# A graph network on one core: bias and relu inside VectorE's product, the last-edge mask on the reciprocals, flags by TensorE, a 16-bit rank row

## The chip, the cores and the metric

The kernel runs on one core of a Trainium2 chip. The metric is the device time of one execution in microseconds, as the median of several runs. The engines are TensorE (PE in the profile, its weight loads PEld), VectorE (DVE), ScalarE (ACT), GpSimd (POOL) and SyncE (SP), which here only issues transfers. Durations in the profile are in us unless ns is written beside them.

## The reference

50000 nodes with 128 features, 12500 edges sorted by destination. Four blocks follow each other, each on a layer norm and relu of the running x, and each adds its result to x:

```python
def gatv2_layer(x, src, dst, edge_attr, Wl, Wr, We, att, b):      # block 1: three of these, relu between them
    xl, xr = (x @ Wl).reshape(-1, H, C), (x @ Wr).reshape(-1, H, C)
    ea = (edge_attr @ We).reshape(-1, H, C)
    xj = xl[src]
    e = leaky_relu(xj + xr[dst] + ea, 0.2)
    logits = einsum('ehc,hc->eh', e, att)
    m = segment_max(logits, dst)
    ex = exp(logits - m[dst])
    denom = segment_sum(ex, dst)
    out = segment_sum(ex / (denom[dst] + 1e-16) * xj, dst)
    return out + b
```

Block 2 is a graph convolution with self loops, block 3 three sparse products along the edges (the hops), block 4 eight convolutions gated by a softmax. Only the nodes that have edges need the edge work, so the kernel keeps rows per edge: where a node has several incoming edges, the last of them carries the node's value.

## The kernel before

The program is a list of stages (`phase`, line 44). Each is a block in which every engine has its own instruction stream, written out by hand, and the streams meet only at semaphores; a barrier of all engines ends each stage. So a stage starts when the one before has stored its last result. Edges go in 25 chunks of 500 (`CH`), as 4 tiles of 125 rows (`T`, `P`), and a stage's loads use 5 buffers in turn (`SLOTS`). `chunk_steps` (line 397) runs a stage's body once per step, with `stage(d)` the chunk that came in d steps earlier; the first ten steps are written out and the rest loop.

The stages that the change touches, in their order:

- `ranks` (line 192) finds for each edge how many earlier edges have the same key. For each of 100 tiles and both keys VectorE compares a row of the numbers 0 to 511, `K.iota`, with the tile's column values (lines 285 and 287), which gives 0/1 matrices in bf16; TensorE sums them into counts and looks counts up, GpSimd makes a transposed comparison (line 331), and VectorE takes two dot products per key (`dot`, lines 295 and 301).
- `flags` (line 424), at `flags_d`, spreads two 0/1 columns of the edge records, "first edge of its node" and "not the last edge", along all 128 partitions: VectorE multiplies the identity with the column, TensorE sums it with ones, ScalarE copies the result to `K.nstart` and `K.nlast`. `start_form` (line 837) then turns `K.nstart` into the bounds -1e30 and +1e30 in one pass.
- `gat` (line 517), three times, is the attention layer, with features along partitions and edges along columns. Per chunk GpSimd gathers rows, TensorE transposes and multiplies them, VectorE scans the maximum (line 787), ScalarE takes two exponentials, and VectorE scans the sums `den` and `num` (lines 822 and 824). TensorE spreads the reciprocal `rden` to `ps_r`, and VectorE's product `o` = `num` x `ps_r` (line 772) is the layer's output ahead of the bias. ScalarE adds the bias and takes the relu twice (lines 700 and 701), once into `ht`, which TensorE transposes for the store, and once into `K.hd`, which stays in SBUF. The first layer also does the layer norm of what it gathers, so VectorE and ScalarE have more work in it.
- `spread_back` (line 474), after each layer: VectorE zeroes all but the last edge of each node (line 481) and scans backwards over all 12500 columns (line 483), so that each edge has its node's value.
- `gcn_messages` and, after another `spread_back`, `gcn_update` (line 1042), which moves the rows of both ends of each edge through memory.
- `flags` again, at `flags_j`, for the records in src order, into the room of `K.nlast`; then three `hop` stages that scan with them.

The lines that the change replaces in the layer:

```python
nc.vector.tensor_tensor(o[:], num[w][:, 1:CH + 1], ps_r[:, 0:CH], ALU.mult).then_inc(s.s_o, 1)
...
nc.scalar.activation(flat(ht), o[:], fn, bias=K.bcol[:, l:l + 1])
nc.scalar.activation(K.hd[:, bass.ds(at, CH)], o[:], fn, bias=K.bcol[:, l:l + 1])
```

Of the kernel before, what the change touches and what calls it, by code (L numbers as in the profile page):

```python
# [13 lines left out]
F32, I32, BF16 = mybir.dt.float32, mybir.dt.int32, mybir.dt.bfloat16  # L14
ALU, ACT = mybir.AluOpType, mybir.ActivationFunctionType
D = 128
P = 125
T = 4
CH = P * T
SLOTS = 5  # L20
# [403 lines left out]
def flags(nc, K, at, table, words, outs, width):  # L424

    with phase(nc, at, ["s_diag", "s_ps", "s_cp"], ["rec"]) as (block, s):
        rec = [s.sb(f"rec{u}", [P, T, width]) for u in range(SLOTS)]
        diag = s.sb("diag", [P, len(words), T, P], BF16)
        ps = [s.ps(f"ps{n}", [D, CH]) for n in range(len(words))]

        @block.sync
        def _(sp):
            for i in peeled(sp, K.NI):
                for u in range(SLOTS):

                    sp.wait_ge(s.s_diag, i * SLOTS)
                    hold(sp, s)
                    sp.dma_start(rec[u][0:LOW], rows_of(table, i * (SLOTS * CH) + u * CH)[0:LOW]).then_inc(s.rec[u], 16)
                    sp.dma_start(rec[u][LOW:P], rows_of(table, i * (SLOTS * CH) + u * CH)[LOW:P]).then_inc(s.rec[u], 16)

        @block.vector
        def _(v):
            for i in peeled(v, K.NI):
                for u in range(SLOTS):
                    v.wait_ge(s.rec[u], (i + 1) * MOVED)
                    v.wait_ge(s.s_ps, cnt(i, u))
                    for n, w in enumerate(words):
                        nc.vector.tensor_tensor(diag[:, n], K.identb[0:P, 0:P].unsqueeze(1).to_broadcast((P, T, P)),
                                                rec[u][:, :, w:w + 1].to_broadcast((P, T, P)), ALU.mult)
                    nc.vector.drain().then_inc(s.s_diag, 1)  # L450

        @block.tensor
        def _(pe):
            for i in peeled(pe, K.NI):
                for u in range(SLOTS):
                    pe.wait_ge(s.s_diag, cnt(i, u) + 1)
                    pe.wait_ge(s.s_cp, cnt(i, u))
                    for n in range(len(words)):
                        last = nc.tensor.matmul(ps[n][:], K.onesb[0:P, :], diag[:, n].rearrange("p t e -> p (t e)"),
                                                start=True, stop=True)  # L460
                    last.then_inc(s.s_ps, 1)

        @block.scalar
        def _(act):
            for i in peeled(act, K.NI):
                for u in range(SLOTS):
                    act.wait_ge(s.s_ps, cnt(i, u) + 1)
                    hold(act, s)
                    for n in range(len(words)):
                        last = nc.scalar.copy(outs[n][:, span(i, u)], ps[n][:])  # L470
                    nc.scalar.drain().then_inc(s.s_cp, 1)


def spread_back(nc, K, at, x):

    with phase(nc, at, []) as (block, s):
        @block.vector
        def _(v):
            E = K.E

            nc.vector.scalar_tensor_tensor(out=x[:], in0=K.nlast[:], scalar=-1.0, in1=x[:], op0=ALU.add, op1=ALU.mult)
            v.drain()
            nc.vector.tensor_tensor_scan(x[:, E - 1::-1], K.nlast[:, E - 1::-1], x[:, E - 1::-1], 0.0,
                                         ALU.mult, ALU.subtract)
# [32 lines left out]
def gat(nc, K, a, l):  # L517
# [8 lines left out]
    with phase(nc, f"gat{l}", names, ["rec", "gat", "keep"]) as (block, s):  # L526
# [17 lines left out]
        o = s.sb("o", [D, CH])  # L544
# [71 lines left out]
        def _(pe):  # L616
            def body(n, u, stage):
# [35 lines left out]
                if c5:  # L653
                    c, w, at = c5
                    pe.wait_ge(s.s_h, c + 1)
# [41 lines left out]

# [1460 lines left out]
```

## Time and profile before

| | us |
|---|---|
| median of 3 runs (lowest to highest) | 5228.34 (5224.92 to 5232.48) |
| profiled execution | 5221.8 |
| its span, first to last instruction | 5220.0 |
| busy in the span: TensorE | 3146.5 (60%) |
| VectorE | 3434.8 (66%) |
| ScalarE | 2266.7 (43%) |
| GpSimd | 2288.7 (44%) |
| granted TensorE clock, mean | 0.762 of full speed |

A busy time is the sum of an engine's instructions; idle time on an engine costs only where the stage waits for it. In an order-of-time view a row has its start, its duration, engine, line, operation, output and inputs, and in brackets how long the engine was idle before it and what ended that.

### The profile page before, as it was taken

The numbers are of one execution on the slowest core, as the hardware profiler recorded it, in microseconds if no ns is written. First come the engines' busy times: TensorE is split into PE (matmuls) and PEld (weight loads), VectorE is DVE, ScalarE is ACT, GpSimd is POOL, SyncE is SP. The second block draws the span as 40 slices with busy tenths as digits, with TensorE's granted clock in tenths as the row PEclk, the third lists the DMA queues.
The fourth block names the chain that finished last, engine by engine and source line by source line (L and its number), as shares of the span: only waits on it lengthen the run. The fifth ranks groups of instructions, "written<-read, shape, count | busy, mean of one in ns | idle before, by whom it ended". The sixth has DMA issues, their size and how long they took to land. (4 is left out here: it accounts for less than half of the span.)

```text
span 5220.0 us, 59933 instructions
## 1 busy us (share of the span) xinstructions
PE 3146.5 (60%) x11618; PEld 1736.6 (33%) x11618; DVE 3434.8 (66%) x11144; ACT 2266.7 (43%) x5188; POOL 2288.7 (44%) x1913
## 2 busy tenths in 40 slices
PE   4776777773766584861214533332322389999998
PEld 1223444450444242441113412222322233333333
DVE  6995666663766686875455533445445378888888
ACT  2335877873554252543541210002323255555554
POOL 3556766712663452524314447777888800000000
PEclk9998999985787796985556655555555599999999
DMA  2003444432332131216649923443333322222221
GB/s 108 0 0 78 119 113 113 117 104 57 84 86 66 40 62 31 60 44 134 167 112 192 218 49 77 79 79 82 81 79 80 74 77 81 77 79 81 75 81 62
DMA packets 663013, 443.52 MB, mean 85 GB/s; under 512 B 280210, under 2 KB 589695, under 8 KB 662403
## 3 DMA queue, kind: packets, MB, share of 16 engines
q1 hardware_dynamic: 388376, 261.22, 18.1%
q0 software_dynamic: 128000, 96.21, 9.8%
q10 hardware_dynamic: 146381, 83.38, 5.7%
q8 instruction: 74, 1.21, 0.1%
q14 instruction: 182, 1.49, 0.1%
HBM read 233.67 MB, written 210.61 MB: 85 GB/s over the span
## 5 line engine op out<-in xcount | busy, mean ns | idle before, releaser
L1964 PE MATMUL last_ps_z<-k_w,last_at 128*128 128x512 f32 x1568 | 746.8, 609 | 0.0
L2058 DVE SCALAR_TENSOR_TENSOR last_res<-last_zc,last_gate,last_res 128x128 f32<-128x128 f32 (+1 forms) x1960 | 558.2, 346 | 41.9 <-issue 1.3
L608 POOL DMA_INDIRECT gat_g<-gat_out,gat_rec x200 | 252.3, 1261 | 399.8 <-DMA gat_rec<-records_d 314.1
L1964 PEld LDWEIGHTS last_ps_z<-k_w,last_at 128*128 128x128 f32 x1568 | 275.2, 190 | 319.8 <-issue 319.8
L608 POOL DMA_INDIRECT gat_g<-in_x,gat_rec x200 | 254.0, 1270 | 267.5 <-issue 244.6
L2019 ACT ACTIVATE last_zc<-last_ps_z 128x768 f32<-128x768 f32 x392 | 319.8, 816 | 63.1 <-PE last_ps_z L1964 44.9
L1227 POOL DMA_INDIRECT hop_g<-hop,hop_rec x200 | 251.5, 1258 | 91.3 <-issue 57.3
L1352 POOL DMA_INDIRECT gate_g<-hops_sum,gate_rec x200 | 244.2, 1221 | 76.2 <-issue 60.4
L1340 POOL DMA_INDIRECT node_rows<-gate_row,gate_rec x200 | 250.2, 1251 | 61.0 <-issue 60.4
L1544 POOL DMA_INDIRECT first_recinf<-node_info,first_recidx x200 | 242.4, 1212 | 77.0 <-issue 60.6
L1374 PE MATMUL gate_ps_m<-k_ident,gate_msg 125*128 125x125 f32 x100 | 27.4, 429 | 383.8 <-DVEq L1468 383.8
L2022 ACT ACTIVATE last_zg<-last_ps_z,last_gate 128x128 f32<-128x128 f32 (+1 forms) x784 | 249.5, 382 | 0.9 <-DVE last_gate L2047 0.9
L1241 ACT COPY hop_orow<-hop_ps_o 125x512 f32<-125x512 f32 x75 | 44.0, 586 | 462.7 <-PE hop_ps_o L1260 462.7
L1961 PE MATMUL last_ps_z<-k_b3s,k_onesb 3*128 3x512 bf16 (+1 forms) x784 | 215.1, 376 | 45.8 <-ACT last_zg L2022 45.8
L902 POOL DMA_INDIRECT msg_g<-gat_out,msg_rec x100 | 122.8, 1228 | 249.7 <-DMA msg_rec<-records_d 174.3
L1092 POOL DMA_INDIRECT upd_g<-gcn_sum,upd_rec x100 | 126.9, 1269 | 199.7 <-DMA upd_rec<-records_d 155.9
L331 POOL TENSOR_SCALAR rank_ohpt_src<-rank_pbi_src,k_part 98x125 f32<-98x125 int32 x100 | 117.3, 1173 | 205.3 <-DVE rank_pbi_src L279 178.1
L2010 ACT ACTIVATE last_gate<-last_gate 128x32 f32<-128x32 f32 x98 | 22.5, 230 | 385.7 <-DVE last_gate L2037 385.7
L1254 PE MATMUL hop_ps_m<-k_ident,hop_m 125*128 125x125 f32 x300 | 82.1, 429 | 163.5 <-DVEq L1274 163.5
L1273 DVE TENSOR_TENSOR hop_m<-hop_g,hop_rec 125x512 f32<-125x512 f32 x75 | 51.9, 692 | 187.5 <-DMA hop_g<-hop,hop_rec 127.6
L1552 POOL DMA_INDIRECT records_d<-first_rec,first_recpos x100 | 118.9, 1189 | 124.4 <-DVEq L1645 96.7
L232 PE MATMUL rank_ps_look_src<-k_cnt_src,rank_ohpt_src 98*125 98x512 f32 x200 | 122.0, 695 | 84.0 <-DVE rank_junk_src L295 70.0
(334 smaller groups left out, 9051.6 us busy)
## 6 DMA issues: line engine op xcount, KB each, us to landing
node_rows<-first_row SPq DMA_DIRECT2D x97, 528.0 KB
last_row<-node_rows SPq DMA_DIRECT2D x97, 528.0 KB
first_x<-in_x SPq DMA_DIRECT2D x97, 256.0 KB
out<-last_res SPq DMA_DIRECT2D x97, 256.0 KB
gat_out<-gat_orow SPq DMA_DIRECT2D x75, 224.0 KB
hop<-hop_orow ACTq DMA_DIRECT2D x50, 224.0 KB
gat_rec<-records_d SPq DMA_DIRECT2D x75, 84.0 KB
k_keyb_src<-in_src ACTq DMA_DIRECT2D x1, 6000.0 KB, 19.5
```

The costliest lines, as they stand in the source:

```text
L608: nc.gpsimd.indirect_dma_start(g[w][:, k * T + t, :], None, src[:, :], bass.IndirectOffsetOnAxis(ap=rec[w][:].bitcast(I32)[:, t, word:word ...
L902: nc.gpsimd.indirect_dma_start(g[w][:, t, :], None, K.tab[2][:, :], bass.IndirectOffsetOnAxis(ap=rec[w][:].bitcast(I32)[:, t, R_RHO:R_RHO ...
L1092: nc.gpsimd.indirect_dma_start(g[w][:, t, :], None, K.tabu[:, :], bass.IndirectOffsetOnAxis(ap=rec[w][:].bitcast(I32)[:, t, R_RHO:R_RHO + ...
L1227: nc.gpsimd.indirect_dma_start(g[u][:, t, :], None, source[:, :], bass.IndirectOffsetOnAxis(ap=rec[u][:].bitcast(I32)[:, t, word:word + 1] ...
L1340: nc.gpsimd.indirect_dma_start(K.rows[:, :], bass.IndirectOffsetOnAxis(ap=rec[w][:].bitcast(I32)[:, t, word:word + 1], axis=0), row[w][:, ...
L1352: nc.gpsimd.indirect_dma_start(g[w][:, k * T + t, :], None, K.taba[:, :], bass.IndirectOffsetOnAxis(ap=rec[w][:].bitcast(I32)[:, t, word:w ...
L1544: nc.gpsimd.indirect_dma_start(R.inf[r % 2][:, n, t, :], None, K.info[:, :], bass.IndirectOffsetOnAxis(ap=R.idx[:, n, r * KR + t:r * KR + ...
L1961: return nc.tensor.matmul(ps_z[b][0:q, hs, :], K.onesb[0:3, 0:q], K.b3s[:, hs, :], start=start, stop=not start)
L1964: return nc.tensor.matmul(ps_z[b][0:q, hs, :], at_[c % 2][:, t, 0:q], K.w3[:, hs, :], start=start, stop=not start)
L2019: nc.scalar.activation(zc[c % 2][0:q, t], ps_z[j % ZB][0:q, 0:CHAIN, :], ACT.Relu).then_inc(s.s_relu, 1)
L2022: nc.scalar.activation(zg[c % 2][0:q, k, t, :], ps_z[j % ZB][0:q, CHAIN + k, :], ACT.Relu, scale=gate[c % 3][0:q, t, CHAIN + k:CHAIN + k + ...
L2058: nc.vector.scalar_tensor_tensor(out=res[w][0:q, t, :], in0=zc[c % 2][0:q, t, k, :], scalar=gate[c % 3][0:q, t, k:k + 1], in1=before, op0= ...
```

## The change

Six things:

- The rank row `K.iota` is a 16-bit integer row; it was fp32.
- The bias is added to the projected rows `ps_xj` in the product that weights them with the exponentials, so it is a part of the weighted mean (the weights of a node sum to one). The relu is taken on `num` in the product with the reciprocals, which now writes `ht` itself; ScalarE copies `ht` to `K.hd`.
- The mask of the last edge is multiplied into the reciprocals `rden` (125 x 8 elements per chunk), from a small table `K.lastm`. The whole-row mask ahead of the backward scan goes in the three layers; it stays for the messages.
- `flags` makes its flags on TensorE: the record's column, read with a step of zero as a 125 x 128 weight, times the identity. VectorE writes the bounds straight from PSUM, so the pass `bounds` goes, and it writes `K.lastm`. The chunks are written out, with no loop, on TensorE, ScalarE and VectorE.
- The stage `flags_j` goes. `gcn_update` loads the src-order records too, has TensorE make the flag and ScalarE copy it to `K.nstartj`.
- TensorE's transposes of `ht` wait for VectorE's product, where they waited for ScalarE.

```diff
-            K.iota, K.part = sb(c1, "iota", [D, LO]), sb(c1, "part", [D, 1])
+            K.iota, K.part = sb(c1, "iota", [D, LO], I16), sb(c1, "part", [D, 1])
...
+def flag_columns(rec, t, word):
+    half = 2 * word + 1
+    return rec[:].bitcast(BF16)[:, t, half:half + 1].to_broadcast((P, D))
...
+def flags(nc, K):
...
+        @block.tensor
+        def _(pe):
+            for c in range(K.NCH):
+                w, b = c % SLOTS, c % 2
+                pe.wait_ge(s.rec[w], turn(c, w) * MOVED + MOVED)
+                if c > 1:
+                    pe.wait_ge(s.s_start, c - 1)
+                    pe.wait_ge(s.s_last, c - 1)
+                for t in range(T):
+                    nc.tensor.matmul(ps_start[b][:, t, :], flag_columns(rec[w], t, R_NSTART), K.identb[0:P, 0:P],
+                                     start=True, stop=True)
+                    last = nc.tensor.matmul(ps_last[b][:, t, :], flag_columns(rec[w], t, R_NLAST), K.identb[0:P, 0:P],
+                                            start=True, stop=True)
+                last.then_inc(s.s_ps, 1)
+        @block.scalar
+        def _(act):
+            for c in range(K.NCH):
+                act.wait_ge(s.s_ps, c + 1)
+                nc.scalar.copy(K.nlast[:, c * CH:(c + 1) * CH], row(ps_last[c % 2])).then_inc(s.s_last, 1)
+        @block.vector
+        def _(v):
+            for c in range(K.NCH):
+                v.wait_ge(s.rec[c % SLOTS], turn(c, c % SLOTS) * MOVED + MOVED)
+                nc.vector.tensor_scalar(K.lastm[:, c * T:(c + 1) * T], rec[c % SLOTS][:, :, R_NLAST], -1.0, 1.0,
+                                        ALU.mult, ALU.add)
+                v.wait_ge(s.s_ps, c + 1)
+                nc.vector.tensor_scalar(K.nstart[:, c * CH:(c + 1) * CH], row(ps_start[c % 2]), 2 * BIG, -BIG,
+                                        ALU.mult, ALU.add).then_inc(s.s_start, 1)
...
-            nc.vector.scalar_tensor_tensor(out=x[:], in0=K.nlast[:], scalar=-1.0, in1=x[:], op0=ALU.add, op1=ALU.mult)
-            v.drain()
+            if not masked:
+                nc.vector.scalar_tensor_tensor(out=x[:], in0=K.nlast[:], scalar=-1.0, in1=x[:], op0=ALU.add, op1=ALU.mult)
+                v.drain()
...
-                    pe.wait_ge(s.s_h, c + 1)
+                    pe.wait_ge(s.s_o, c + 1)
...
-                    act.wait_ge(s.s_tr, c)
-                    fn = ACT.Relu if l < 2 else ACT.Identity
-                    nc.scalar.activation(flat(ht), o[:], fn, bias=K.bcol[:, l:l + 1])
-                    nc.scalar.activation(K.hd[:, bass.ds(at, CH)], o[:], fn, bias=K.bcol[:, l:l + 1])
-                    nc.scalar.drain().then_inc(s.s_h, 1)
+                    nc.scalar.copy(K.hd[:, bass.ds(at, CH)], flat(ht)).then_inc(s.s_h, 1)
...
+                    v.wait_ge(s.s_tr, c)
                     v.wait_ge(s.s_h, c)
-                    nc.vector.tensor_tensor(o[:], num[w][:, 1:CH + 1], ps_r[:, 0:CH], ALU.mult).then_inc(s.s_o, 1)
+                    if l < 2:
+                        nc.vector.scalar_tensor_tensor(out=flat(ht), in0=num[w][:, 1:CH + 1], scalar=0.0, in1=ps_r[:, 0:CH],
+                                                       op0=ALU.max, op1=ALU.mult).then_inc(s.s_o, 1)
+                    else:
+                        nc.vector.tensor_tensor(flat(ht), num[w][:, 1:CH + 1], ps_r[:, 0:CH], ALU.mult).then_inc(s.s_o, 1)
...
                     nc.vector.reciprocal(rden[:], rden[:])
+                    v.drain()
+                    nc.vector.tensor_tensor(rden[:], rden[:],
+                                            K.lastm[:, bass.ds(c * T, T)].unsqueeze(2).to_broadcast((P, T, 2)), ALU.mult)
...
-                    nc.vector.tensor_tensor(wx[:], xp[:], ps_xj[:], ALU.mult).then_inc(s.s_pj, 1)
+                    nc.vector.scalar_tensor_tensor(out=wx[:], in0=ps_xj[:], scalar=K.bcol[:, l:l + 1], in1=xp[:],
+                                                   op0=ALU.add, op1=ALU.mult).then_inc(s.s_pj, 1)
...
 def gcn_update(nc, K):
+                        sp.wait_ge(s.s_flag, c - SLOTS + 1)
+                        hold(sp, s)
+                    sp.dma_start(recj[w][0:LOW], rows_of(K.recj, at)[0:LOW]).then_inc(s.recj[w], 16)
+                    sp.dma_start(recj[w][LOW:P], rows_of(K.recj, at)[LOW:P]).then_inc(s.recj[w], 16)
                     sp.dma_start(rec[w][0:LOW], rows_of(K.recd, at)[0:LOW]).then_inc(s.rec[w], 16)
...
+                    pe.wait_ge(s.recj[w], turn(c, w) * MOVED + MOVED)
+                    pe.wait_ge(s.s_put, c)
+                    for t in range(T):
+                        last = nc.tensor.matmul(ps_f[:, t, :], flag_columns(recj[w], t, J_NSTART),
+                                                K.identb[0:P, 0:P], start=True, stop=True)
+                    last.then_inc(s.s_flag, 1)
                     pe.wait_ge(s.s_y, c + 1)
...
                     nc.scalar.copy(yst[:], ps_s[:]).then_inc(s.s_ys, 1)
+                    act.wait_ge(s.s_flag, c + 1)
+                    nc.scalar.copy(K.nstartj[:, bass.ds(at, CH)], ps_f[:].rearrange("p t e -> p (t e)")).then_inc(s.s_put, 1)
...
-                flags(nc, K, "flags_d", K.recd, (R_NSTART, R_NLAST), (K.nstart, K.nlast), REC)
-                start_form(nc, K, "bounds", True)
+                flags(nc, K)
                 for l in range(3):
                     gat(nc, K, a, l)
-                    spread_back(nc, K, f"spread{l}", K.hd)
-                start_form(nc, K, "factors", False)
+                    spread_back(nc, K, f"spread{l}", K.hd, True)
+                start_factors(nc, K)
                 gcn_messages(nc, K)
-                spread_back(nc, K, "spread_u", K.u)
+                spread_back(nc, K, "spread_u", K.u, False)
+                K.nstartj = K.nlast
                 gcn_update(nc, K)
-                K.nstartj = K.nlast
-                flags(nc, K, "flags_j", K.recj, (J_NSTART,), (K.nstartj,), 4)
```

## Rows read from the trace of the kernel before

**Rows 1.** Stretches: span, busy by engine (instructions), clock, DMA share, GB/s.
```profile
57.00:401.00 344.00, 262.33 (x600) 99.82 (x600) 333.84 (x1399) 117.15 (x200) 183.58 (x200) 0.94 0.00 0
1180.31:1254.90 74.59, 24.96 (x50) 3.35 (x50) 35.12 (x51) 26.34 (x50) 0.00 (x0) 0.50 0.17 32
1254.90:1689.42 434.52, 288.40 (x1050) 176.07 (x1050) 273.97 (x804) 226.62 (x501) 253.97 (x200) 0.75 0.33 80
1689.42:1702.68 13.26, 0.00 (x0) 0.00 (x0) 13.18 (x2) 0.00 (x0) 0.00 (x0) 0.50 0.00 1
1729.53:2014.14 284.61, 219.08 (x950) 125.50 (x950) 203.35 (x353) 131.37 (x225) 125.55 (x100) 0.90 0.26 54
2756.32:3005.70 249.38, 125.27 (x600) 113.36 (x600) 135.05 (x375) 60.00 (x150) 126.86 (x100) 0.62 0.99 216
3005.70:3053.11 47.41, 14.61 (x25) 2.59 (x25) 16.98 (x25) 14.40 (x25) 0.00 (x0) 0.50 0.15 5
```

**Rows 2.** Groups by line, rank stage: busy us, mean ns, idle before, releasers.
```profile
L331 POOL TENSOR_SCALAR rank_ohpt_src<-rank_pbi_src,k_part 98x125 f32<-98x125 int32 x100 | 117.3, 1173 | 205.3 <-DVE rank_pbi_src L279 178.1 <-PE rank_ps_count_dst L234 19.2 <-PE rank_ps_count_src L234 6.7
L287 DVE TENSOR_SCALAR rank_ohc_src<-k_iota,rank_colc_src 125x512 bf16<-125x512 f32 x100 | 48.2, 482 | 0.0
```

**Rows 3.** Order of time, VectorE in the second attention layer.
```profile
1901.36 0.17 DVE L807 TENSOR_SCALAR gat_rden<-gat_ps_r 125x8 f32<-125x8 f32 x1 [0.19 <-issue]
1901.60 0.20 DVE L809 RECIPROCAL gat_rden<-gat_rden 125x8 f32<-125x8 f32 x1
...
1905.46 0.68 DVE L831 SCALAR_TENSOR_TENSOR gat_el<-gat_ps_e,gat_er 128x500 f32<-128x500 f32 x1 [0.19 <-issue]
...
1907.47 1.25 DVE L787 TENSOR_TENSOR_SCAN gat_m<-k_nstart,gat_m,gat_ps_l 128x500 f32<-128x500 f32 x1 [0.69 <-PE gat_ps_l L624]
...
1911.05 0.17 DVE L807 TENSOR_SCALAR gat_rden<-gat_ps_r 125x8 f32<-125x8 f32 x1 [0.19 <-issue]
```

**Rows 4.** VectorE's waits in the first attention layer: us, times, longest.
```profile
DVE gat_el L831 <- ACT gat_er L747: 31.4, 25, 6.5
```

**Rows 5.** Line 459, the flags' products: ns min/median/max, first and last start.
```profile
L459 PEld LDWEIGHTS flags_d_ps_ps<-flags_d_diag,k_onesb x50: 102/105/118, 1184.0 to 1247.6; 125*128 125x128 bf16 x50
L459 PE MATMUL flags_d_ps_ps<-flags_d_diag,k_onesb x50: 574/611/626, 1184.0 to 1248.0; 125*128 125x500 bf16 x50
```

**Rows 6.** Order of time, TensorE's transposes in the update stage.
```profile
2773.39 0.41 PE L1108 MATMUL upd_ps_s<-k_ident,upd_vv 125*128 125x125 f32 x1
2773.39 0.23 PEld L1109 LDWEIGHTS upd_ps_d<-k_ident,upd_vv 125*128 125x128 f32 x1
2773.59 0.41 PE L1109 MATMUL upd_ps_d<-k_ident,upd_vv 125*128 125x125 f32 x1
```

**Rows 7.** Order of time, dst-order flags: first product, two loads of a later chunk.
```profile
1182.62 1.27 DVE L448 TENSOR_TENSOR flags_d_diag<-k_identb,flags_d_rec 125x500 bf16<-125x500 bf16 x2 [6.50 <-DMA flags_d_rec<-records_d]
...
1225.32 0.32 SPq L438 DMA_DIRECT2D flags_d_rec<-records_d  x1
...
1225.91 0.32 SPq L439 DMA_DIRECT2D flags_d_rec<-records_d  x1
```

**Rows 8.** Line 843, the bounds pass.
```profile
L843 DVE TENSOR_SCALAR k_nstart<-k_nstart x1: 3416/3416/3416, 1250.8 to 1250.8; 128x12500 bf16<-128x12500 bf16 x1
```

**Rows 9.** Line 481, the mask ahead of the backward scan.
```profile
L481 DVE SCALAR_TENSOR_TENSOR k_hd<-k_nlast,k_hd x4: 13178/13178/13178, 1689.4 to 2716.2; 128x12500 f32<-128x12500 bf16 x4
```

**Rows 10.** The page's groups: a pass with a scalar operand from memory.
```profile
L2058 DVE SCALAR_TENSOR_TENSOR last_res<-last_zc,last_gate,last_res 128x128 f32<-128x128 f32 (+1 forms) x1960 | 558.2, 346 | 41.9 <-issue 1.3
```

**Rows 11.** Order of time, end of the first attention layer.
```profile
1681.75 0.67 DVE L772 TENSOR_TENSOR gat_o<-gat_num,gat_ps_r 128x500 f32<-128x500 f32 x1 [3.87 <-PE gat_ps_r L676]
...
1683.85 1.22 PE L659 MATMUL gat_ps_o<-k_ident,gat_ht 128*125 128x128 f32 x4 [2.13 <-ACTq L702]
```

**Rows 12.** DMA queues from 3005 to 3050, src-order flags: packets, MB, share of 16 engines.
```profile
q1 hardware_dynamic: 13225, 0.20, 15.9%
```

**Rows 13.** DMA queues from 2756 to 3000, update stage.
```profile
q1 hardware_dynamic: 66125, 28.01, 49.3%
```

More of the change, by code:

```diff
@@ L420, in again_chunk @@
     return not isinstance(n, int) or n >= SLOTS
[L424 to L429, printed above, removed]
+def flag_columns(rec, t, word):
+    half = 2 * word + 1
+    return rec[:].bitcast(BF16)[:, t, half:half + 1].to_broadcast((P, D))
@@ L431, in _, with body @@
+def flags(nc, K):
+    with phase(nc, "flags_d", ["s_ps", "s_start", "s_last"], ["rec"]) as (block, s):
+        rec = [s.sb(f"rec{u}", [P, T, REC]) for u in range(SLOTS)]
+        ps_start = [s.ps(f"start{b}", [D, T, P]) for b in (0, 1)]
+        ps_last = [s.ps(f"last{b}", [D, T, P]) for b in (0, 1)]
+        row = lambda ps: ps[:].rearrange("p t e -> p (t e)")
         @block.sync
         def _(sp):
[L433 to L439, printed above, removed]
+            def body(n, u, stage):
+                if c := stage(0):
+                    c, w, at = c
+                    if again_chunk(n):
+                        sp.wait_ge(s.s_ps, c - SLOTS + 1)
+                        hold(sp, s)
+                        sp.wait_ge(s.s_start, c - SLOTS + 1)
+                        hold(sp, s)
+                    sp.dma_start(rec[w][0:LOW], rows_of(K.recd, at)[0:LOW]).then_inc(s.rec[w], 16)
+                    sp.dma_start(rec[w][LOW:P], rows_of(K.recd, at)[LOW:P]).then_inc(s.rec[w], 16)
+            chunk_steps(sp, K, 0, body)
+        @block.tensor
[17 more added lines that the diff above has]
+                nc.scalar.copy(K.nlast[:, c * CH:(c + 1) * CH], row(ps_last[c % 2])).then_inc(s.s_last, 1)
@@ L441, in _ @@
         @block.vector
         def _(v):
[L443 to L474, printed above, removed]
+            for c in range(K.NCH):
[5 more added lines that the diff above has]
+                                        ALU.mult, ALU.add).then_inc(s.s_start, 1)
@@ L834, in _, with start_factors @@
             chunk_steps(v, K, 5, body)
-def start_form(nc, K, at, bounds):
-    with phase(nc, at, []) as (block, s):
+def start_factors(nc, K):
+    with phase(nc, "factors", []) as (block, s):
         @block.vector
         def _(v):
-            if bounds:
-                nc.vector.tensor_scalar(K.nstart[:], K.nstart[:], 2 * BIG, -BIG, ALU.mult, ALU.add)
-            else:
-                nc.vector.tensor_scalar(K.nstart[:], K.nstart[:], 0.0, None, ALU.is_gt)
+            nc.vector.tensor_scalar(K.nstart[:], K.nstart[:], 0.0, None, ALU.is_gt)
 def gcn_messages(nc, K):
@@ L1051, in gcn_update @@
         L = ln_bufs(s, T)
+        recj = [s.sb(f"recj{u}", [P, T, 4]) for u in range(SLOTS)]
+        ps_f = s.ps("f", [D, T, P])
         yst, ydt = s.sb("yst", [D, T, P]), s.sb("ydt", [D, T, P])
```

12 lines of the change are left out of this document (7 added, 5 removed).

## The prediction, made before the changed kernel was run

> **What bounds the kernel now.** The program is a row of stages with a barrier between each two, so the question is not which engine is busiest over 5220.0 us but what ends last in each stage that the diff touches. I read in this order: the page's first list, which names no single bound (VectorE 66%, TensorE 60%); the busy time of every engine in the stretches of the touched stages [rows 1]; then the groups, waits and order of time inside them.
>
> In the rank stage VectorE is busy 333.84 of 344.00 us while TensorE is at 262.33, so VectorE's instructions add up to the stage [rows 1, 2]. The flag stages have no full engine: TensorE, VectorE and ScalarE hand each chunk on in turn, and the granted clock is 0.50 (the 1.2 GHz level). The mask stretch ahead of each backward scan is one VectorE instruction with everything else idle. In the second attention layer the chain runs through VectorE alone except for one wait: the max scan waits 0.69 us for TensorE's logits, and one round takes 9.69 us (1901.36 to 1911.05) [rows 3]. The first layer is different: VectorE waits there for ScalarE in 25 chunks, 31.4 us in all [rows 4]. The update stage holds no engine over 135 us of 249, but its DMA engines are at 0.99 [rows 1].
>
> **Spread.** Three of the four mask instructions go (the fourth, on the messages, stays), each with a whole stretch to itself: 3 x 13.26 = 39.8 us saved [rows 1]. What is late next is the scan that stood behind, which loses nothing and needs the same barrier.
>
> **Src-order flags.** Their stage, from its first load to the first load of the hop stage, goes: 47.4 us saved [rows 1]. What it did comes back under *Update*.
>
> **Dst-order flags.** Stage and the bounds pass behind it took 74.59 us [rows 1]. New are, per chunk: 8 TensorE products of 125 columns with a 128-column bf16 weight load each, one ScalarE copy, one VectorE pass over 500 PSUM elements (about 0.68 us) and one small mask instruction (about 0.17) [rows 3]. Two PSUM pairs let the engines run beside each other, so the slowest counts.
> TensorE: a 500-column bf16 product lasted 611 ns, so a 125-column one is at most 153; the load took 105 [rows 5]. In the update stage, at the low level too, fp32 transposes of 125 columns with 230 ns loads stand 0.20 us apart, so loads lie beside products [rows 6]. From this 8 x 0.105 = 0.84 us if it goes by the load, 8 x 0.20 = 1.6 if it goes by that step, 8 x (0.105 + 0.153) = 2.1 if nothing overlaps.
> SP: in the loop two loads of a chunk stand 0.59 us apart [rows 7], so 1.18 per chunk, and two waits in place of one make it some 1.25 (estimate). I take SP as the slowest: the row for bf16 loads is nearer than the fp32 one. The stage is then 2.3 us until the first data (1182.62 - 1180.31, [rows 7]), 24 x 1.25 = 30, and some 2.5 for the last chunk and the barrier: 35, so 39.6 saved. Bounds: 1.18 per chunk gives 33 (41.6 saved), 1.6 gives 43 (31), 2.1 gives 55 (20).
>
> **Rank row.** With fp32 in and bf16 out the 512-element comparison takes 482 ns [rows 2]. A VectorE pass whose input and output are both 2 bytes wide took 3416 ns for 12500 elements [rows 8]. Two 1-element-per-cycle passes, 13178 ns for 12500 and 0.68 us for 500, give 1.04 ns per element and 157 ns fixed [rows 3, 9]; a pass with a per-partition scalar read from memory took 346 ns for 128, so that operand costs 346 - 157 - 133 = 56 more [rows 10]. So the comparison runs now at (482 - 157 - 56) / 512 = 0.53 ns per element, two per cycle, and [rows 8] at 0.26, four per cycle. The 512 comparison would save 512 x 0.26 = 133 ns, the 98 one 26, for two keys and 100 tiles 2 x 100 x 0.159 = 31.8 us.
> The Trainium skill (*VectorE: DVE Perf Modes*, "What auto-detection actually checks") says that the mode is chosen by 16-bit width and layout, not by float against integer; the trace agrees for bf16 with 0.26 ns, and shows no 16-bit integer. By that rule the integer row gains all that is worked out here; by the rows alone it stays open.
> TensorE does not take over, with 2.62 us per tile (262.33 / 100) against a new 3.1. But on the first of each four tiles VectorE waits for the count of the tile just before (the wait is on c*T + max(t, 1)), and it comes there earlier now. That gives back between nothing and the gain of that tile, 25 x 0.32 = 8 us; I take 4: 28 saved. GpSimd's comparison, 1173 ns for src [rows 2], runs beside it. If the integer row got no wider mode, 0 would be saved.
>
> **Attention.** Added on VectorE: the mask product on the 125 x 8 reciprocals. Two neighbours of that size start 0.24 us apart [rows 3]. The bias as a per-partition scalar costs 0.056 [rows 10]; the relu rides in a pass of the same shape. In layers two and three both stand in the chain: 25 x 0.30 = 7.4 us each, 14.8 lost (12 without the operand's price, 20 at a third more). In layer one the additions come behind the layer-norm shift that ScalarE waits for, and ahead of the wait for ScalarE that costs 31.4 / 25 = 1.26 us per chunk [rows 4]; that covers 0.30, so nothing (7.4 if the cover is gone).
> ScalarE loses one of its two passes, and TensorE's transposes wait for VectorE instead of for ScalarE. In the loop this buys nothing: ScalarE is not in the chain. At the end of each layer it is: product end 1682.42, transposes 1683.85 [rows 11], so 1.4 x 3 = 4.2 saved (0 if SP's stores end last anyway). The product now waits for the transposes of the chunk before; these run a whole round earlier.
>
> **Update.** Two more loads per chunk go out on SP ahead of the record load that GpSimd waits for, some 1.2 us of issue [rows 7]; TensorE gets 4 products and ScalarE one copy, and both are idle for half of the stage or more [rows 1]. The price is DMA time. In the src-order flag stage these loads took 15.9% of 45 us, 7.2 us of all engines, for 13225 packets [rows 12]; in the update stage a packet of the SP queue is dearer, 49.3% of 244 us over 66125, which gives 24 us for 13225 [rows 13]. DMA is full there, so a gain is excluded; nothing is lost only if the loads fall into the last 1%. I take 10, nearer to the row of the same loads.
> The Trainium skill (*DMA: Bandwidth & Descriptors*, "Specifications") asks for at least 512 B per transfer for line rate and names a read-modify-write below it; these rows have 16 B, and [rows 12] shows them cheap per packet all the same. By that rule, with each priced as a full packet of this stage, the sum would be 14 us higher.
>
> **Sum.** 39.8 + 47.4 + 39.6 + 28 + 4.2 - 14.8 - 10 = 134.2 us saved. The profiled execution took 5221.8 us (span 5220.0): 5087.6. The median of the runs is 5228.34, 6.5 above it, so the forecast for the median is 5094. The integer cast of the rank row at the start costs what the old one did.
>
> **Rivals.**
> - *The 16-bit row runs at the old rate.* For: no row has a 16-bit integer. Against: [rows 8]. Then 5094 + 28 = 5122. Chance 8%.
> - *The flags' price is not hidden*: products and loads of TensorE in turn (20 more) or the update's packets at the dear price (14 more): 5108 to 5128. For: no row has a bf16 load between 125-column products. Against: [rows 6]. 5%.
> - *The src-order flags move and don't vanish*: the record load behind the two new ones starves GpSimd, and update grows by 47: 5131. For: DMA at 0.99 [rows 1]. Against: five slots of loads run ahead. 3%.
> - *Slower: TensorE's clock in the rank stage.* It is granted 0.94 there [rows 1]. If it stood at the low level throughout, 0.50, a tile would take TensorE 2.62 x 0.94 / 0.50 = 4.9 us (estimate), the stage 493 in place of 344: 5094 + 28 + 149 = 5271. It decides from 3.44 + 1.06 = 4.5 us per tile, a granted clock of 0.55. For: the clock is below full speed there at times. Against: TensorE gets the same work in less time, so it does not idle more. 2%.
>
> **How the numbers follow.** The forecast, 5094, has 80%, the rivals 18%, and 2% go to mixtures that end within 0.2%, about what a measurement of this kernel can tell from no change. Its own range is 5080 to 5110: the flags at 31 to 41.6, update at 0 to 24, the rank wait at 0 to 8, attention at 12 to 22, not all at one end. Down to 5076 and up to 5126 takes in the integer row at the old rate and the unhidden flags. Faster by over 0.2%: 0.95; within: 0.02; slower: 0.03.
>
> **What would show it.** Right: no mask instruction ahead of three scans; no stage between update and the hops; the first flag stage near 35 us with SP's loads back to back; the 512 comparison near 0.35 us and the rank stage near 316; rounds of 9.99 us in layers two and three and an unchanged first layer; update some 10 us longer. Wrong: a comparison still at 0.48, TensorE filling the flag stage, rounds that grow by more than 0.4, or an update stage over 275 us.

## The result, and the profile after

The changed kernel takes 5085.91 us (median of 4 runs, 5080.5 to 5089.87) against 5230.41 for the kernel before (4 runs on the same chip): a ratio of 0.9723, 95% interval 0.9707 to 0.974. The forecast was 5094. The profiled execution of the changed kernel was the longest of its four (5089.87 us, span 5088.2), so stage by stage it shows 131.8 us less than the profile of before, where the medians are 144.5 apart.

The stretches that answer to [rows 1], in the same columns (span, busy time of TensorE, its weight loads, VectorE, ScalarE and GpSimd, granted clock, DMA share, GB/s): rank stage, first flag stage, first layer, backward scan, second layer, third layer, update.

```profile
57.00:367.00 310.00, 244.63 (x600) 93.25 (x600) 299.63 (x1399) 116.77 (x200) 150.28 (x200) 0.99 0.00 0
1149.79:1183.98 34.19, 20.46 (x200) 15.54 (x200) 19.32 (x50) 14.41 (x25) 0.00 (x0) 0.70 0.38 71
1183.98:1617.97 433.99, 286.92 (x1050) 168.24 (x1050) 279.22 (x829) 209.08 (x476) 254.00 (x200) 0.74 0.33 80
1617.97:1644.85 26.88, 0.00 (x0) 0.00 (x0) 26.20 (x1) 0.00 (x0) 0.00 (x0) 0.50 0.00 0
1644.85:1937.88 293.03, 221.26 (x950) 126.67 (x950) 209.06 (x378) 113.58 (x200) 122.64 (x100) 0.89 0.24 53
1964.73:2258.78 294.05, 221.55 (x950) 127.54 (x950) 208.97 (x378) 113.48 (x200) 123.06 (x100) 0.89 0.24 53
2663.99:2916.54 252.55, 130.27 (x700) 117.76 (x700) 135.60 (x375) 72.10 (x175) 128.91 (x100) 0.64 0.95 214
```

The first flag stage and its bounds went from 74.59 to 34.19 us, a mask with its scan from 40.11 to 26.88, the first layer stayed (434.52 and 433.99), the second grew from 284.61 to 293.03, update from 249.38 to 252.55, and the src-order flag stage (47.41) is gone. The third layer went from 281.60 to 294.05; a second profile of the kernel before, taken later, has 285.41 for it.

Two groups of the rank stage, which answer to [rows 2]:

```profile
L331 POOL TENSOR_SCALAR rank_ohpt_src<-rank_pbi_src,k_part 98x125 f32<-98x125 int32 x100 | 88.3, 883 | 202.6 <-DVE rank_pbi_src L279 183.6 <-PE rank_ps_count_dst L234 16.1 <-PE rank_ps_count_src L234 1.5
L287 DVE TENSOR_SCALAR rank_ohc_src<-k_iota,rank_colc_src 125x512 bf16<-125x512 int16 x100 | 34.9, 349 | 0.0
```

The comparison fell from 482 to 349 ns. GpSimd's, in the first line, fell too, from 1173 to 883, though nothing in it was changed (the last section).

VectorE in the second layer, in order of time; it answers to [rows 3]:

```profile
1822.37 0.17 DVE L820 TENSOR_SCALAR gat_rden<-gat_ps_r 125x8 f32<-125x8 f32 x1 [0.19 <-issue]
1822.61 0.20 DVE L822 RECIPROCAL gat_rden<-gat_rden 125x8 f32<-125x8 f32 x1
1822.98 0.17 DVE L825 TENSOR_TENSOR gat_rden<-gat_rden,k_lastm 125x8 f32<-125x8 f32 x1 [0.17 <-issue]
1823.34 0.74 DVE L833 SCALAR_TENSOR_TENSOR gat_wx<-gat_ps_xj,k_bcol,gat_xp 128x500 f32<-128x500 f32 x1 [0.20 <-issue]
...
1828.89 1.26 DVE L800 TENSOR_TENSOR_SCAN gat_m<-k_nstart,gat_m,gat_ps_l 128x500 f32<-128x500 f32 x1 [0.69 <-PE gat_ps_l L636]
...
1832.43 0.17 DVE L820 TENSOR_SCALAR gat_rden<-gat_ps_r 125x8 f32<-125x8 f32 x1 [0.19 <-issue]
```

In the kernel before, the weighting follows the reciprocal of [rows 3] directly:

```profile
1901.98 0.68 DVE L816 TENSOR_TENSOR gat_wx<-gat_xp,gat_ps_xj 128x500 f32<-128x500 f32 x1 [0.19 <-issue]
```

The round is 10.06 us where it was 9.69. From the reciprocal's start to the weighting is 0.73 now (1823.34 - 1822.61); it was 0.38 (1901.98 - 1901.60). The wait of the max scan for TensorE is still 0.69. The mask's product has a pause of 0.17 ahead of it that nothing in the profile explains ("issue").

The end of that layer, TensorE and VectorE in order of time, answers to [rows 11]:

```profile
1931.74 0.68 DVE L782 SCALAR_TENSOR_TENSOR gat_ht<-gat_num,gat_ps_r 128x500 f32<-128x500 f32 x1 [3.63 <-PE gat_ps_r L688]
...
1932.47 1.22 PE L671 MATMUL gat_ps_o<-k_ident,gat_ht 128*125 128x128 f32 x4 [0.77 <-DVE gat_ht L782]
```

The transposes start 0.73 behind the product's start (1932.47 - 1931.74), where they started 2.10 behind it in [rows 11].

The DMA queue in the update stage from 2664 to 2908, packets, MB and share of 16 engines; it answers to [rows 13]:

```profile
q1 hardware_dynamic: 79350, 28.22, 48.0%
```

These are 13225 packets more than before, and the queue's share is 48.0% where it was 49.3%.

### The profile page after: what moved, and what is told of

Read it like the earlier page. It is cut to its first block and busy times, and to the rows that moved or that the text cites. A ratio compares the mean times of both kernels' runs of the same rounds, so it can differ in the third digit from the quotient of the medians.

```text
span 5088.2 us, 59834 instructions
## 1 busy us (share of the span) xinstructions
PE 3124.1 (61%) x11843; PEld 1741.6 (34%) x11843; DVE 3347.6 (66%) x11190; ACT 2199.2 (43%) x5088; POOL 2253.5 (44%) x1913
## 3 DMA queue, kind: packets, MB, share of 16 engines
q8 instruction: 76, 1.25, 0.1%
## 5 line engine op out<-in xcount | busy, mean ns | idle before, releaser
L331 POOL TENSOR_SCALAR rank_ohpt_src<-rank_pbi_src,k_part 98x125 f32<-98x125 int32 x100 | 88.3, 883 | 202.6 <-DVE rank_pbi_src L279 183.6
L1874 DVE SCALAR_TENSOR_TENSOR first_row<-first_h,first_ps_y 128x512 f32<-128x512 f32 x98 | 67.4, 687 | 155.6 <-ACTq L1803 155.6
```

## The experiments

Each kernel starts from the changed one, save the second look at the kernel before. Times are medians, and a ratio is to the kernel before on the same chip.

### The mask in the sum: what does its product cost?

```diff
-tensor_scalar(K.lastm[...], rec[...][:, :, R_NLAST], -1.0, 1.0, ALU.mult, ALU.add)
+tensor_scalar(K.lastm[...], rec[...][:, :, R_NLAST], BIG, 1e-16, ALU.mult, ALU.add)
...
-tensor_scalar(rden[:], ps_den, 1e-16, None, ALU.add)
+tensor_tensor(rden[:], ps_den, K.lastm[...], ALU.add)
 reciprocal(rden[:], rden[:])
-tensor_tensor(rden[:], rden[:], K.lastm[...], ALU.mult)
```

> The table of the last edge is added to the denominators (1e-16 for a node's last edge, 1e30 for the others) ahead of the reciprocal, in the instruction that added 1e-16 before; the separate product on the reciprocals is gone. Theory A (the product and the wait for its writes stand in the chain of layers two and three, 0.36 us of each loop round of 10.06): rounds of about 9.70, the two layers 25 x 0.36 = 9 us shorter each, layer one unchanged (its cover holds), 18 us less in all than the changed kernel, about 5068. Rival B (the longer rounds come from the bias operand and the relu form instead, or the round is held by the wait for the logits): rounds stay within 0.1 of 10.06 and the time within 5 us of 5086.

Measured: 5074.87 us, 0.9709 (0.9695 to 0.9723). Layers two and three are 5.7 and 6.8 us shorter (287.34, 287.27), the first unchanged (434.31). Most looped rounds take 9.83 and the written-out ones 9.59, where the changed kernel has 10.06 and 9.83. VectorE in the second layer:

```profile
1812.25 0.68 DVE L808 TENSOR_TENSOR gat_ta<-gat_ta,k_nstart 128x500 f32<-128x500 f32 x1
1813.22 0.17 DVE L820 TENSOR_TENSOR gat_rden<-gat_ps_r,k_lastm 125x8 f32<-125x8 f32 x1 [0.29 <-issue]
1813.46 0.20 DVE L823 RECIPROCAL gat_rden<-gat_rden 125x8 f32<-125x8 f32 x1
1813.86 0.74 DVE L830 SCALAR_TENSOR_TENSOR gat_wx<-gat_ps_xj,k_bcol,gat_xp 128x500 f32<-128x500 f32 x1 [0.20 <-issue]
```

The expectation took the product's price too high: 0.23 came back of the 0.36. The pause moved with the table. In the looped rounds of these two layers the instruction that reads `K.lastm` now waits 0.29 to 0.37, where the same place in the changed kernel waits 0.19 to 0.26, some 0.10 less. In the changed kernel the pause of 0.17 stands ahead of the product in 45 of 75 rounds, 7.5 us in all, just the looped ones, and in these 45 VectorE's queue has a register operation at the product's line.

### The layers written out: is it the table's address?

```diff
-chunk_steps(v, K, 5, body)
+chunk_steps(v, K, 5, body, K.NI)      # and so on the other four engines: no loop, all 25 chunks written out
```

> The changed kernel with the 25 chunks of the three attention layers written out, where the first ten were written out and the other 15 looped. Theory A (the change costs 0.31 per round, as recorded, in rounds that are written out: 9.83 against 9.52; the further 0.10 in the looped rounds, 10.06 against 9.65, is the new table's address, computed from the loop's register ahead of the product): all rounds of layers two and three near 9.83, 15 x 0.23 = 3.5 us less per layer, layer one 0 to 3 less: 7 to 10 us less in all than the changed kernel. Rival B (the looped rounds are longer because the engines' phases differ there, not for the address): rounds stay at 10.06 from the tenth on. Rival C (more code to bring in stalls the engines): layers longer than 294.

Measured: 5065.51 us, 0.9691 (0.9675 to 0.9708). Layers two and three are 5.2 and 4.7 us shorter (287.84, 289.34). The first took 430.21, but it lies between 430.2 and 434.1 in the profiles that leave the layers as the change has them, so no gain is shown there. VectorE in the second layer, a round that was looped before:

```profile
1859.35 0.17 DVE L820 TENSOR_SCALAR gat_rden<-gat_ps_r 125x8 f32<-125x8 f32 x1 [0.19 <-issue]
1859.59 0.20 DVE L822 RECIPROCAL gat_rden<-gat_rden 125x8 f32<-125x8 f32 x1
1859.87 0.17 DVE L825 TENSOR_TENSOR gat_rden<-gat_rden,k_lastm 125x8 f32<-125x8 f32 x1
```

The pause is gone, the product follows at 0.28, and 19 of the 24 rounds are 9.83 or 9.84 in layer two as in layer three. So the recorded 0.30 per chunk is what the two additions cost where addresses are constants (9.83 against 9.52); in a loop another 0.10 comes for the address that the loop's register sets. Loops cost the kernel before something here too: 9.65 looped against 9.52 written out. This kernel drops the loops of all five engines at once; that the 0.10 belongs to the table rests on the pause, which moved with the table in the experiment above and is gone here.

### The rank row back in fp32

```diff
-K.iota = sb(c1, "iota", [D, LO], I16)
+K.iota = sb(c1, "iota", [D, LO])
```

> The changed kernel with the rank row in fp32 again. Theory A (the row's width alone sets the comparison's mode): the 512-element comparison back to 0.48 us, the rank stage back to 350 us from 316, 34 us more than the changed kernel, about 5120. Rival B (part of the gain came from elsewhere in the stage, for instance from TensorE's clock, 0.99 against 0.94): the stage comes back to less than 340. GpSimd's src comparison, which the change does not touch, took 1173 ns before and 883 after: if it follows VectorE's comparisons it is near 1170 again here, if it follows the change elsewhere it stays near 883.

Measured: 5118.37 us, 0.9793 (0.9776 to 0.9809). The rank stage, from its first VectorE instruction to the next stage's, takes 350.7 us. It took 351.3 and 349.1 in two profiles of the kernel before, and 317.2 to 321.6 in eleven with the integer row. Two groups of that stage:

```profile
L331 POOL TENSOR_SCALAR rank_ohpt_src<-rank_pbi_src,k_part 98x125 f32<-98x125 int32 x100 | 117.3, 1173 | 206.2 <-DVE rank_pbi_src L279 194.7 <-PE rank_ps_count_src L234 6.6 <-PE rank_ps_count_dst L234 3.5
L287 DVE TENSOR_SCALAR rank_ohc_src<-k_iota,rank_colc_src 125x512 bf16<-125x512 f32 x100 | 48.2, 482 | 0.0
```

The row's type alone accounts for the whole stage, and GpSimd's comparison goes back to 1173 ns with it.

### The first flag stage: what sets its 34 us?

One load per chunk in place of two:

```diff
-sp.dma_start(rec[w][0:LOW], rows_of(K.recd, at)[0:LOW]).then_inc(s.rec[w], 16)
-sp.dma_start(rec[w][LOW:P], rows_of(K.recd, at)[LOW:P]).then_inc(s.rec[w], 16)
+sp.dma_start(rec[w][:], rows_of(K.recd, at)).then_inc(s.rec[w], 16)
```

> In the first flag stage each chunk's records come in one load of all 125 partitions in place of two (112 and 13). Theory A (SyncE, with two issues and two waits per chunk at 1.17 to 1.24 us, is the slowest there): the stage falls from 34.2 to about 2.4 + 24 x 0.95 + 2.5 = 28 us, where VectorE (0.17 + 0.68 and the hand-over) comes next. Rival B (the data's way through the DMA engines sets the step: one load over 125 partitions spreads worse over 16 engines): the stage stays at 34 or grows, with waits of TensorE for the records of over 0.5 us in every chunk. Rival C (TensorE, 8 products 0.105 apart and the hand-over): the stage stays near 34 with no waits for the records.

The same, with the odd chunks issued by ScalarE:

```diff
+for c in range(0, K.NCH, 2): load(sp, c)
...
+load(act, 1); load(act, 3)
+for c in range(K.NCH):
+    if c % 2 and c + 4 < K.NCH: load(act, c + 4)
```

> One load of 125 partitions per chunk in the first flag stage, as in the run with one load, but the even chunks are issued by SyncE and the odd ones by ScalarE, so that two queues feed the stage. With one queue a chunk came every 1.18 us, with one issue per chunk as with two, the issues themselves blocked for up to 1.57 us, while the DMA engines were busy to a third. Theory A (one queue hands out 500 transfers of a chunk in 1.18 us and no faster): the stage falls from 34.4 to 28 to 30 us, and VectorE and TensorE come next at 0.95 to 1.05 per chunk. Rival B (the engines or the memory set the 1.18): the stage stays at 34.

Measured: 5081.77 us, 0.9731 (0.9714 to 0.9749), and 5085.09, 0.972 (0.9702 to 0.9737); the stage takes 34.44 and 33.77 us. Neither half the issues nor a second queue helped. The DMA view says why. It is given for 16 us in the middle of the stage, tenths of the engines' time in 40 slices and then GB/s, first with one load per chunk:

```profile
DMA  3333343333433333436334333333333333333334
GB/s 82 81 80 82 82 81 82 81 81 82 82 81 82 79 81 82 81 81 123 91 72 78 81 81 80 79 72 70 80 81 81 81 70 81 78 72 79 82 72 80
```

and in the changed kernel, with the loads split into 112 and 13 partitions:

```profile
DMA  8018207300650380570004804810920830650057
GB/s 153 0 28 164 48 6 161 73 20 0 120 114 6 52 175 13 115 139 14 8 4 75 161 5 64 162 14 6 188 47 0 178 62 2 136 102 0 0 93 147
```

Unsplit loads run without a gap at a third of the engines and 81 GB/s. Split loads come in bursts of up to 188 GB/s with idle time between. So the two kernels take 34 us for different reasons. The Trainium skill (*DMA: Bandwidth & Descriptors*, "Why a DMA increments its semaphore by 16 and not by 1") says that a transfer uses the largest number of engines up to 16 that divides its partitions: 5 for 125 and 16 for 112, that is 5/16 = 31% (an estimate from that rule). The steady third agrees with it.

Only the two flag words of each record, in two loads as in the changed kernel:

```diff
+two = rows_of(K.recd, at)[:, :, R_NSTART:R_NLAST + 1]
-sp.dma_start(rec[w][0:LOW], rows_of(K.recd, at)[0:LOW]).then_inc(s.rec[w], 16)
+sp.dma_start(rec[w][0:LOW], two[0:LOW]).then_inc(s.rec[w], 16)        # and so for LOW:P
```

> The first flag stage loads only the two flag words of each record (8 bytes in place of 192), still 500 transfers per chunk and two issues on SyncE. One queue or two, one issue or two, a chunk came every 1.18 us until now, with the DMA engines busy to a third. Theory A (the number of transfers sets the 1.18 us: some 2.4 ns for each of the 500): the stage stays at 34 us. Rival B (the bytes set it, 96 KB in 1.18 us are 81 GB/s): a chunk comes in less than 0.3 us, VectorE and TensorE come next at 0.95 to 1.05 per chunk, and the stage falls to 28 to 30 us.

Measured: 5085.67 us, 0.9743 (0.9728 to 0.9759), the stage 34.39. A twenty-fourth of the bytes changed nothing, so it isn't the bytes; the number of transfers and the issue on SyncE were both left. SyncE's first load of each chunk in the changed kernel, at the end of the written-out part and at the end of the loop:

```profile
1157.74 0.31 SPq L449 DMA_DIRECT2D flags_d_rec<-records_d  x1
...
1158.74 0.31 SPq L449 DMA_DIRECT2D flags_d_rec<-records_d  x1
...
1178.12 0.32 SPq L449 DMA_DIRECT2D flags_d_rec<-records_d  x1
...
1179.29 0.32 SPq L449 DMA_DIRECT2D flags_d_rec<-records_d  x1
```

Written out they come 1.00 apart, looped 1.17 at the end and 1.37 on average ((1179.29 - 1158.74) / 15), and TensorE waits for the records in 19 of the 25 chunks. The last kernel below (its edit stands there) has this loop written out. Its stage:

```profile
1150.39:1178.78 28.39, 18.91 (x200) 14.49 (x200) 18.91 (x50) 14.38 (x25) 0.00 (x0) 0.77 0.46 86
```

28.39 us, with most of the loads 0.94 to 0.95 apart from the tenth chunk on: the issue on SyncE set the changed kernel's stage, as recorded.

### The update stage: what do the src-order loads cost?

Loaded twice per chunk, and, in a second kernel, for the first five chunks only. The second makes the flags of the other twenty chunks from those records, so it leaves out their own src-order flags:

```diff
 sp.dma_start(recj[w][...], rows_of(K.recj, at)[...]).then_inc(s.recj[w], 16)     # 0:LOW and LOW:P
+sp.dma_start(rec2[w][...], rows_of(K.recj, at)[...]).then_inc(s.recj[w], 16)
```

> In the update stage the two loads of the src-order records are issued twice per chunk, into two sets of buffers, so 13225 packets more. The stage took 249.4 us before and 252.5 in the changed kernel. Theory A (the loads' packets are the price of the flags, as cheap as the stage grew): 3 us more, 255 to 257. Rival B (10 us, the recorded size, partly hidden until now): 259 to 263. Rival C (SyncE's issue is free and the packets fall into gaps; the 3 us came from TensorE's products and ScalarE's copy): 252 to 253. Rival D (each packet as dear as the mean of its queue): 24 us more, 276.

```diff
+else:      # only in the first turn of the five buffers
     sp.dma_start(recj[w][...], rows_of(K.recj, at)[...]).then_inc(s.recj[w], 16)
```

> In the update stage the src-order records are loaded for the first five chunks alone; the flags of all later chunks are made from those (so the flags of the src order are left out beyond them). TensorE's products and ScalarE's copies stay. The update stage took 252.6, 249.8, 255.8 and 247.6 us in the four profiles that load them once, 257.2 with the loads doubled, 249.4 in the kernel before. Theory A (5 us for 13225 packets, as between once and twice): 246 to 248. Rival B (the packets cost nothing, the stages differ by chance): 250 to 254. Rival C (10 us, as recorded): about 241.

The kernel before once more, for a second profile:

> The kernel before once more, for a second profile of its stages. If the stages differ from one profile to the next by chance alone, its update stage (249.4 in the first) lies anywhere from 245 to 254 and the part behind the update and the src-order flags (2166.9, against 2168.7 to 2171.8 in the changed kernels) at 2167 to 2171; if the part at the end is slower through the change, it is 2166 to 2168 again.

Measured: 5098.78 us, 0.9761 (0.9744 to 0.9777), with the loads doubled; 5082.25, 0.9717 (0.9701 to 0.9734), with five chunks; 5230.78 in one run for the kernel before. The update stage, loaded twice:

```profile
2663.59:2920.78 257.19, 131.88 (x700) 119.20 (x700) 135.72 (x375) 72.23 (x175) 131.53 (x100) 0.65 0.93 211
```

and for five chunks only:

```profile
2666.35:2912.27 245.92, 128.29 (x700) 117.07 (x700) 136.28 (x375) 71.12 (x175) 126.14 (x100) 0.66 0.97 219
```

The kernel before had 249.38 and 247.81 (mean 248.6). All ten profiles that load once lie between 247.6 and 257.0, mean 250.9. So the change cost 2.3 us by the means. By the two experiments it is 257.2 - 245.9 = 11.3 for 1.8 sets of loads, 6.3 a set, but each is a single profile in a spread of 9 us. So 2 and 6 are two rough estimates of the cost, and no closer one is shown. That every packet costs its queue's mean, 24 us a set, does not fit: a whole set more gave 257.2. What comes behind the stages of the change, from the first load of the hop stage to the end, took 2169.6 us in the second profile of before and 2166.9 in the first, with 2167.3 to 2171.8 in the changed kernels: no difference is shown there.

### The last mask, and the edits joined

The messages' sums are masked chunk by chunk by VectorE, where ScalarE copied them, and the mask ahead of the fourth scan goes:

```diff
-nc.scalar.copy(K.u[:, bass.ds(at, CH)], us[:, 1:CH + 1])
...
+v.wait_ge(s.s_sum, c + 1)
+nc.vector.scalar_tensor_tensor(out=K.u[:, bass.ds(at, CH)], in0=K.nlast[:, bass.ds(at, CH)], scalar=-1.0,
+                               in1=us[:, 1:CH + 1], op0=ALU.add, op1=ALU.mult)
```

> The last mask over all columns, the one ahead of the messages' backward scan, goes as well: VectorE writes the messages' sums masked, chunk by chunk (500 columns, 0.68 us), where ScalarE copied them unmasked. Theory A (in this stage VectorE is idle for more than half of the time and the pass lies beside its wait for ScalarE): the message stage stays at 333 to 336 us and the 13.2 us of the mask go: 13 less than the changed kernel, about 5073. Rival B (ScalarE's copy was in the chain, so that the stage gains from its going too): the message stage falls by up to 25 x 0.7 = 17 us more. Rival C (the pass stands in the chain): the stage grows by 25 x 0.68 = 17 and nothing is won.

Measured: 5059.99 us, 0.9672 (0.9652 to 0.9691). The message stage in the changed kernel, and with this edit:

```profile
2289.75:2623.87 334.12, 79.78 (x300) 62.08 (x300) 152.39 (x727) 164.82 (x401) 122.41 (x100) 0.50 0.68 161
```

```profile
2299.24:2621.78 322.54, 79.84 (x300) 62.12 (x300) 169.16 (x752) 152.11 (x376) 122.17 (x100) 0.50 0.68 167
```

VectorE has 16.8 us more to do, ScalarE 12.7 less, and the stage is 11.6 shorter. With the mask's 13.3 us that is 25. From the message stage's first load to the update's it is 349.4 us here, and 370.0 to 375.8 in the nine changed kernels without this edit. ScalarE's copies were in the chain (rival B).

Three of the edits in one kernel (the mask in the sum, the layers written out, the messages' mask):

> Three of the edits in one kernel: the last-edge table added to the denominators, the attention layers' chunks written out, the messages masked chunk by chunk. Theory A (they act in different rounds and stages and add up; with the rounds written out the table's address costs nothing, so the product's place gives its full 0.24): rounds of 9.59 in layers two and three, 12 us less than the written-out layers alone, the message stage and its mask 25 less: 5065 - 12 - 25 = 5028. Rival B (the rounds are held by something else once the product is gone, the round of the kernel before was 9.52 at best): rounds of 9.75 or more, 5036 or more.

Measured: 5029.76 us, 0.963 (0.961 to 0.965). Most rounds of layers two and three take 9.59, and these layers 281.37 and 279.92 us: less than the 284.61 and 281.60 (283.14 and 285.41 in the second profile) of the kernel before, with the bias and the mask inside; its own written-out rounds take 9.52, so the two still cost some 0.07 a round. The edits add up.

The same with SyncE's loads of the first flag stage written out:

```diff
-chunk_steps(sp, K, 0, body)
+for c in range(K.NCH): load(sp, c)        # two loads per chunk, as before
```

> The kernel with the three edits joined, and the first flag stage's loads on SyncE written out in place of looped from the tenth chunk on; two loads per chunk as in the changed kernel. In that kernel SyncE was never more than two chunks ahead of TensorE there; its first ten chunks, written out, were issued 1.00 us apart, the other 15, looped, 1.37 apart. Theory A (the issue on SyncE sets the stage, and the single loads of 125 partitions were slower for another reason, the way they spread): issues 1.0 apart throughout, the stage falls by up to 15 x 0.37 = 5.5 us, from 34.7 to 29 or 30, where VectorE and TensorE come next. Rival B (the records' transfers come no faster than one chunk in 1.18 us, whoever issues them): the stage stays at 34 to 35, with SyncE running ahead and TensorE waiting for the records. The rest as in the joined kernel: 5030, or 5025 by A.

Measured: 5027.93 us, 0.9614 (0.9598 to 0.9629). It is the fastest here, by the ratios some 57 us below the changed kernel. In the total it can't be told from the kernel with three edits; in the flag stage it is 6.3 us shorter.

## Why the prediction came out, and which terms were off

- **Spread:** 39.8 recorded; each of the three stretches lost 13.2 to 13.3 us, 39.7 in all.
- **Src-order flags:** 47.4 recorded, and the stage is gone.
- **Dst-order flags:** 35 recorded for the stage, 34.19 measured, with SyncE as the slowest, which the last experiment confirms. Its step was taken as 1.25 from a looped row [rows 7] and is 1.23 as a mean of 1.00 written out and 1.37 looped. TensorE's products follow each other 0.105 apart where the granted clock is 0.50 (1178 to 1183.5 us), the lowest of the recorded steps, and 0.055 apart where it is 1.00 (1159 to 1163).
- **Rank row:** 28 recorded, 30.8 measured as the difference of the means (350.2 of two profiles and 319.4 of eleven). The comparison came to 349 ns, 0.266 ns per element by the recorded formula, as in [rows 8]. The trace agrees for a 16-bit integer, too, with what the Trainium skill says on widths (*VectorE: DVE Perf Modes*, "What auto-detection actually checks"). The mis-sized term is the 4 us given back at the first of four tiles. VectorE's wait for a count of the tile before came, 4.9 us in 24 tiles (`DVE rank_ohp_dst L285 <- PE rank_ps_count_dst L234: 4.9, 24, 0.3`), where the profile of before has none at this place, but other waits got shorter: VectorE's idle time is 10.37 us in the stretch shown above (310.00 - 299.63) and was 10.16 in that of [rows 1] (344.00 - 333.84).
- **End of the layers:** 1.4 each recorded. From the last product's start to the next stage's first instruction VectorE needs 6.14 us (1931.74 to 1937.88) where it needed 7.69: 1.55.
- **Attention:** 7.4 per layer recorded, and with the update it is the term that was furthest off. The mean round grew by 0.39 in the second layer and by 0.48 in the third, 9.3 and 11.5 us over 24 rounds. Part of the third layer's figure is the profile of before, which has a first round of 7.47 there; its second profile has none such, and against it the third layer grew by 0.38, 9.2 us. The additions cost 0.31, as worked out, in written-out rounds (9.83 against 9.52). The step missed that the new table is read at an address that depends on the chunk, and that costs 0.10 more in each looped round (1.5 us per layer): 10.06 against 9.65 is 0.41, beyond the 0.4 that the prediction named as a sign of being wrong. Nine written-out rounds at 0.31 and 15 looped ones at 0.41 make 8.9 us per layer. The cause of single rounds of 10.49 to 11.35 in the third layer stays open. The first layer covered the additions, as recorded.
- **Update:** 10 recorded, about 2 or 6 by the two ways of measuring. The packet count came as worked out, 13225 more than in [rows 13]. The way of pricing was off: engine time that the packets took elsewhere was added to a stage whose engines stood at 0.99, and less of it showed. Why the stage had that room stays open, and with a spread of 9 us between profiles no small edit there can be read from one of them.

The misses have opposite signs (rank 3 and update 4 to 8 better, attention 4 to 6 worse), so the total was nearer than its terms, and that is luck. With the measured ones the sum is 39.7 + 47.4 + 40.4 + 30.8 + 4.7 - 20.8 - 4 = 138.2 us, or 140.6 with the third layer against the second profile (18.4 in place of 20.8). The medians are 144.5 apart; the other 4 to 6 are not assigned to a stage, and the changed kernel's runs spread over 9 us (5080.5 to 5089.9).

## What to carry to other kernels

In a row of stages with barriers, price each edit inside its own stage by the wait that ends last there; a pass with everything else idle is worth its whole duration, and a pass on an engine that the stage does not wait for is worth nothing: in the looped rounds of layers two and three ScalarE's dropped pass shows no gain (the written-out rounds grew by the 0.31 that VectorE's additions cost), while in the message stage its dropped copies were worth 11.6 us. When an operation is added to a chain inside a loop, ask whether its operands have constant addresses, and look at the same chain written out and looped: the difference is the loop's price. A mask need not be a product: folded into the sum ahead of a reciprocal it takes the place of an instruction that is there already.

## What the runs showed of the hardware

GpSimd's comparison got shorter without being touched. GpSimd and VectorE in the rank stage, order of time, kernel before and then the changed one:

```profile
201.47 1.29 POOL L331 TENSOR_SCALAR rank_ohpt_src<-rank_pbi_src,k_part 98x125 f32<-98x125 int32 x1 [1.37 <-DVE rank_pbi_src L279]
...
202.14 0.47 DVE L287 TENSOR_SCALAR rank_ohc_dst<-k_iota,rank_colc_dst 125x512 bf16<-125x512 f32 x1
```

```profile
199.19 0.96 POOL L331 TENSOR_SCALAR rank_ohpt_src<-rank_pbi_src,k_part 98x125 f32<-98x125 int32 x1 [1.38 <-DVE rank_pbi_src L279]
...
199.67 0.34 DVE L287 TENSOR_SCALAR rank_ohc_dst<-k_iota,rank_colc_dst 125x512 bf16<-125x512 int16 x1
```

In both, GpSimd ends 0.14 to 0.15 us behind the end of VectorE's second comparison (202.76 and 202.61, 200.15 and 200.01), and so it does in about three of four tiles of both traces (61 of 82 and 68 of 91 rows): there its length follows VectorE's pair. In the other tiles it ends ahead of that comparison. The Trainium skill (*SBUF — State Buffer*, "SBUF: two separate sides") calls the port that the two share a lock that one of them, GpSimd or VectorE in some of its modes, holds for a whole instruction while the other stands still. These rows agree with it; no run here separates it from other reasons.

A load over 125 partitions kept a third of the DMA engines busy at 81 GB/s, and a second queue changed nothing; split into 112 and 13 partitions the same records came in bursts of 188 GB/s.
